# Three fixed PSUM slots, a reordered attention cycle, and the maximum rows of two score blocks on four row groups

## The chip, the core and the metric

The kernel runs on one core of a Trainium2 chip. The metric is device microseconds (us) of one execution. Three runs of the kernel before gave 2082.76, 2087.42 and 2087.95 us; the median is 2087.42. Engines are named as the profile names them: PE is TensorE with PEld its weight loads, DVE is VectorE, ACT is ScalarE, POOL is GpSimd, SP is SyncE.

## What is computed

A small transformer layer: cross-attention of 512 queries over 8192 context rows, then causal self-attention, then a mixture of experts. The change touches only the cross-attention, which is

```python
q = layernorm(x) @ Wq            # 512 x 1024: 16 heads of 64
k = ctx_768 @ Wk                 # 8192 x 1024, context rows have 384 features
v = ctx_768 @ Wv
sim = einsum('bhid,bhjd->bhij', q, k) * 64 ** -0.5
x = x + softmax(sim) @ v @ Wo + bo
```

## The kernel before

`cross_attention` goes over 8 pairs of heads (two heads fill 128 partitions) and, in each pair, over 32 blocks of 256 keys: 256 cycles `c`, with `p, j = at_pair(c)` the pair and the block in it. All factors are split into a high and a low float16 half, so that a product takes three matmuls. What PE does in `cycle(c)` (L426) is, in order:

- `scores(c, n, W)` (L341) for the two halves n of the block: scores of 128 keys by 512 queries of both heads, three pairs of matmuls (L347, L349, L351), one of each pair on partitions 0 to 63 and one on 64 to 127, and a fourth pair (L353) that adds the negative maximum row of each head: `ONE` holds 64.0 in one partition per head and `MR` the row itself, so this pair multiplies one live row and 63 rows of zeros.
- `maxima` (L332), twice: scores of high halves alone, 128 queries by 512 keys, for a block 35 cycles ahead; DVE reduces them (`reduce_maxima`, L596), and from the reductions of a whole pair of heads comes its maximum row.
- `weigh(2c-3)` and `weigh(2c-2)` (L366): 24 matmuls each, the probabilities times the values of the cycle before, added up in the PSUM tensor `O`.
- `project_keys` (L306), 9 matmuls for a block 38 cycles ahead, and `project_values` (L319), 18 matmuls for the next cycle.

ACT takes the exponentials of both halves (`exp`, L523), rounds the keys to float16 (`keys_high`, L495) and the probabilities (`probabilities_high`, L530). POOL takes the low half of the probabilities (L294), which `weigh` waits for with `pl_ready`. DVE takes the low half of the keys (`keys_low`, L570), the values (`values`, L583) and the maxima. The weights of the next pairs are split at j = 12 and j = 20 (`weights_high` on ACT, `w_low` on DVE, L559), the maximum of the next pair is closed at j = 28 (`whole_maximum`, L603), turned into a row by PE at j = 30 (`max_row`, L355) and set into `MR` by DVE (`set_rows`, L613); the sums of the finished pair are divided at j = 1 (`normalise`, L623).

PSUM has eight banks. `O` takes two, and three slots of two banks are shared by scores, maxima and projections. `role(i, c)` turns them by one every cycle: slot 0 of the cycle holds the first scores and then the second maxima, slot 1 the second scores and then keys and values, slot 2 the first maxima. Every engine has its instructions in a written order, and semaphores alone tie the engines together. Keys are projected in cycles up to 217 (256 - 38), maxima in cycles up to 220.

Of the kernel before, what the change touches and what calls it, by code (L numbers as in the profile page):

```python
# [21 lines left out]
P = 128  # L22
# [11 lines left out]
DH = 64  # L34
# [83 lines left out]
def cross_attention(nc, a, keep):  # L118
# [20 lines left out]
    with ExitStack() as ctx:  # L139
# [47 lines left out]
        def role(i, c):  # L187

            return slot[(i - c) % S_SLOTS]
# [4 lines left out]
        def has_v(c):  # L194
            return 0 <= c + 1 < BLOCKS
# [24 lines left out]
        with nc.Block() as block:  # L220
# [50 lines left out]
            @block.gpsimd  # L271
            def _(pool):
                nc.gpsimd.memset(keep.ident[:], 0.0).then_inc(ident_set, 1)
                nc.gpsimd.memset(keep.ident16[:], 0.0).then_inc(ident_set, 1)
                pool.wait_ge(ident_set, 2)
                for m in (keep.ident, keep.ident16):
                    nc.gpsimd.affine_select(out=m[:], in_=m[:], compare_op=ALU.not_equal, fill=1.0, base=0,
                                            pattern=[[-1, P]], channel_multiplier=1).then_inc(ident_set, 1)
                nc.gpsimd.memset(ONE[:], 0.0).then_inc(consts_set, 1)
                nc.gpsimd.memset(MR[:], 0.0).then_inc(consts_set, 1)  # L280
                nc.gpsimd.memset(VT[:, :, :, DH:DH + 1], KV_SCALE).then_inc(consts_set, 1)
                pool.wait_ge(consts_set, 3)
                for _, rows in halves():
                    nc.gpsimd.memset(ONE[rows.start:rows.start + 1], M_UNIT).then_inc(consts_set, 1)

                pool.wait_ge(consts_set, 5)
                for b in range(NBLOCK):
                    pool.wait_ge(ctx_hi, b + 1)
                    pool.wait_ge(ctx_up, b + 1)
                    nc.gpsimd.tensor_tensor(C[:, b, 1], keep.ctx_raw[:, b + RAW_AHEAD], C[:, b, 0],  # L290
                                            ALU.subtract).then_inc(ctx_lo, 1)
                for k in range(2 * BLOCKS):
                    pool.wait_ge(ph_ready, k + 1)
                    nc.gpsimd.tensor_tensor(PL[:, k % P_RING], p32[:, k % P32_RING], ph[:, k % P_RING],  # L294
                                            ALU.subtract).then_inc(pl_ready, 1)

            @block.tensor
            def _(pe):
# [42 lines left out]
                def scores(c, n, W):  # L341
# [43 lines left out]
                def early_cycle(c):  # L385

                    if has_m(c):
                        for n in range(2):
                            unit = 2 * (c + M_AHEAD) + n
                            if unit < 2:  # L390
                                pe.wait_ge(q_hi, 1)
                            pe.wait_ge(k_hi, (unit // 4) * 2 + 2)
                            if unit >= 3:
                                pe.wait_ge(m_red, unit - 2)
                            if c == -1 and n == 1:
                                pe.wait_ge(mr_set, 1)
                            maxima(unit, role(2 + n, c))
                    if has_r(c):
                        pe.wait_ge(m_red, 2 * (c + M_AHEAD) + 1)
                        max_row(0, role(2, c))  # L400
# [10 lines left out]
                    if has_v(c):  # L411
                        pe.wait_ge(m_red, 2 * (c + M_AHEAD))
                        project_values(c + 1, role(1, c)[:, 1])
# [12 lines left out]
                def cycle(c):  # L426
                    p, j = at_pair(c)
                    if has_s(c):
# [3 lines left out]
                        if has_m(c - 1):  # L432
                            pe.wait_ge(m_red, 2 * (c - 1 + M_AHEAD) + 1)
                        else:
                            pe.wait_ge(v_done, c)
                        if has_r(c - 1):
                            pe.wait_ge(mr_set, p + 2)
                        scores(c, 0, role(0, c))
                        if has_m(c - 1):
                            pe.wait_ge(m_red, 2 * (c - 1 + M_AHEAD) + 2)  # L440
                        else:
                            pe.wait_ge(exp_done, 2 * c - 1)
                        scores(c, 1, role(1, c))
                    if has_m(c):
                        pe.wait_ge(k_lo, min(c + K_AHEAD, BLOCKS))
                        pe.wait_ge(v_done, c + 1)
                        maxima(2 * (c + M_AHEAD), role(2, c))
                        pe.wait_ge(exp_done, 2 * c + 1)
                        maxima(2 * (c + M_AHEAD) + 1, role(0, c))
                    if c >= 2:  # L450
                        weigh(2 * c - 3)
                    if j != 1 and 1 <= c <= BLOCKS:
                        weigh(2 * c - 2)
                    if has_r(c):
                        if has_m(c):
                            pe.wait_ge(m_red, 2 * (c + M_AHEAD) + 1)
                        else:
                            pe.wait_ge(v_done, c + 1)
                        max_row(p + 1, role(2, c))
                    if has_k(c) or has_v(c):  # L460
                        pe.wait_ge(exp_done, 2 * c + 2)
                    if has_k(c):
                        project_keys(c + K_AHEAD, role(1, c)[:, 0])
                    if has_v(c):
                        project_values(c + 1, role(1, c)[:, 1])
                    if j == 1 and c <= BLOCKS:
                        weigh(2 * c - 2)

                pe.wait_ge(consts_set, 5)
# [6 lines left out]
            def _(act):  # L476
# [59 lines left out]
                def cycle(c):  # L536
                    exp(2 * c, role(0, c))
                    exp(2 * c + 1, role(1, c))
                    probabilities_high(2 * c)
                    if has_k(c):  # L540
                        keys_high(c + K_AHEAD, role(1, c)[:, 0])
# [14 lines left out]
            def _(dve):  # L556
# [56 lines left out]
                def set_rows(p, W):  # L613

                    dve.wait_ge(r_filled, p + 1)
                    if p == 0:
                        dve.wait_ge(consts_set, 5)
                    for h in range(2):
                        i = nc.vector.tensor_scalar(MR[h * DH:h * DH + 1, p % 2, :], W[0:1, h, :], -1.0, P_SHIFT,  # L619
# [13 lines left out]
                def early_cycle(c):  # L633
                    g = c + K_AHEAD
                    if has_m(c):
                        for n in range(2):
                            reduce_maxima(2 * (c + M_AHEAD) + n, role(2 + n, c))
# [7 lines left out]
                    row_and_weights(c)  # L645

                def row_and_weights(c):
# [3 lines left out]
                    if has_r(c):  # L651
                        set_rows(p + 1, role(2, c))
                    weights_low(c)

                def cycle(c):
                    p, j = at_pair(c)
                    if c >= 1 and has_k(c - 1):
                        keys_low(c - 1 + K_AHEAD, role(1, c - 1)[:, 0])
                    if has_v(c - 1):
                        values(c, role(1, c - 1)[:, 1])  # L660
                    if has_m(c):
                        reduce_maxima(2 * (c + M_AHEAD), role(2, c))
# [4 lines left out]
                    row_and_weights(c)  # L667
# [735 lines left out]
```

## Time and profile before

| what | value |
|---|---|
| median of three runs | 2087.42 us |
| the profiled execution | 2086.07 us, span 2084.3 us |
| mean granted TensorE clock | 0.973 |
| PE, ACT, DVE, POOL busy | 93 %, 63 %, 58 %, 56 % of the span |
| first and last exponential of cross-attention start at | 146 and 1677 us |
| longest waits in it | POOL for ACT's probabilities 476.1 us, ACT's keys for PE 297.9 us, DVE's maxima for PE 251.9 us |

An engine's busy share says how full it is, not what sets the end. The table of waits says for which instruction an engine stood idle; idle time of an engine that is not the bound costs nothing. A timeline row gives start, length, engine, line, what is written from what, the number of instructions merged in the row, and in brackets the idle time before it with what ended it. Matmuls are pipelined: one of 512 columns takes 0.38 us from start to end, but the next can start 0.22 us after it.

### The profile page before, as it was taken

To read this page: it belongs to the slowest core of one execution; us is meant where nothing else is said; L and a number is where in the kernel's file an instruction comes from. 1 tells how busy PE (TensorE), PEld (TensorE's weight loads), DVE (VectorE), ACT (ScalarE), POOL (GpSimd) and SP (SyncE) were. 2 spreads that over 40 slices of the span, in tenths; PEclk is the share of its full clock that TensorE was granted. 3 is DMA by queue.
4 is the path that set the end of the run, shared out by engine and by line. 5 is a ranking of instruction groups with operands and counts; after the bars stand their busy time and mean duration, and the time that the engine had idled before them with its cause. 6 is when DMAs were issued, how large, how long until landed. Compare 5 with 4: busy or idle time off the path is not lost. (4 is left out here: it accounts for less than half of the span.)

```text
span 2084.3 us, 59712 instructions
## 1 busy us (share of the span) xinstructions
PE 1938.7 (93%) x26364; PEld 1291.2 (62%) x26364; DVE 1202.6 (58%) x1758; ACT 1312.4 (63%) x1603; POOL 1172.1 (56%) x576
## 2 busy tenths in 40 slices
PE   6879999999999999999999999999999987768998
PEld 3446666766766676667666766776677753454444
DVE  5885656656655665566566666665531126576453
ACT  5647666666676666666667666666788825564442
POOL 4426667666676666666666766766789940120000
PEclk9999999999999999999999999999999999788999
DMA  6300000000000000000000000000003100004310
GB/s 213 106 5 2 6 6 2 2 6 6 3 2 6 6 2 6 6 2 3 6 6 2 2 6 2 2 2 2 2 23 103 39 2 18 4 2 142 121 60 21
DMA packets 32172, 49.83 MB, mean 24 GB/s; under 512 B 2728, under 2 KB 18216, under 8 KB 31920
## 3 DMA queue, kind: packets, MB, share of 16 engines
q1 hardware_dynamic: 31920, 46.06, 6.9%
q8 instruction: 208, 3.41, 0.7%
q14 instruction: 44, 0.36, 0.1%
HBM read 43.96 MB, written 1.05 MB: 22 GB/s over the span
## 5 line engine op out<-in xcount | busy, mean ns | idle before, releaser
L294 POOL TENSOR_TENSOR pl<-p,ph 128x1024 f16<-128x1024 f32 x512 | 1089.2, 2131 | 476.1 <-ACT ph L534 476.1
L600 DVE TENSOR_REDUCE cmx<-slot 128x2 f32<-128x1024 f32 x512 | 603.7, 1221 | 251.9 <-PE slot L337 251.9
L527 ACT ACTIVATE p<-slot 128x1024 f32<-128x1024 f32 x512 | 496.4, 1021 | 167.3 <-PE slot L353 167.3
L534 ACT ACTIVATE ph<-p 128x1024 f16<-128x1024 f32 x512 | 535.5, 1054 | 0.0
L377 PEld LDWEIGHTS pv<-vt,ph 128*128 128x128 f16 x4096 | 378.5, 97 | 71.3 <-issue 52.5
L377 PE MATMUL pv<-vt,ph 128*128 128x65 f16 x4096 | 413.6, 195 | 3.0 <-POOL pl L294 3.0
L379 PE MATMUL pv<-vt,ph 128*128 128x64 f16 x4096 | 412.0, 196 | 0.0
L381 PE MATMUL pv<-vt,pl 128*128 128x65 f16 x4096 | 410.6, 194 | 0.0
L381 PEld LDWEIGHTS pv<-vt,pl 128*128 128x128 f16 x4096 | 383.2, 100 | 0.0
L379 PEld LDWEIGHTS pv<-vt,ph 128*128 128x128 f16 x4096 | 382.6, 98 | 0.0
L326 PE MATMUL slot<-w_hl,store 128*128 128x128 f16 x4608 | 299.6, 219 | 0.3 <-ACT p L527 0.3
L326 PEld LDWEIGHTS slot<-w_hl,store 128*128 128x128 f16 x4608 | 276.9, 98 | 5.8 <-ACT p L527 0.5
L498 ACT ACTIVATE k_high<-slot 128x256 f16<-128x256 f32 x218 | 83.7, 384 | 297.9 <-PE slot L314 297.9
L314 PE MATMUL slot<-store,w_hl 128*128 128x256 f16 x1962 | 253.1, 275 | 1.0 <-ACT p L527 1.0
L337 PE MATMUL slot<-k_high,queries_then_o 64*128 64x512 f16 x1024 | 194.2, 384 | 57.3 <-DVE vt L593 31.5
L573 DVE SCALAR_TENSOR_TENSOR k_low<-slot,k_high 128x256 f16<-128x256 f32 x218 | 92.3, 423 | 202.7 <-ACT k_high L498 201.9
L347 PE MATMUL slot<-queries_then_o,k_high 64*128 64x512 f16 x1024 | 196.9, 381 | 0.4 <-DVE max_rows L619 0.4
L353 PE MATMUL slot<-max_rows,unit_rows 64*128 64x512 f16 x1024 | 194.2, 376 | 0.0
L349 PE MATMUL slot<-queries_then_o,k_low 64*128 64x512 f16 x1024 | 194.2, 376 | 0.0
L351 PE MATMUL slot<-queries_then_o,k_high 64*128 64x512 f16 x1024 | 194.2, 376 | 0.0
L591 DVE TENSOR_SCALAR vt<-slot 128x256 f16<-128x256 f32 x256 | 109.0, 426 | 147.1 <-PE slot L326 147.0
L314 PEld LDWEIGHTS slot<-store,w_hl 128*128 128x128 f16 x1962 | 178.5, 99 | 21.2 <-ACT p L527 1.6
(180 smaller groups left out, 1723.9 us busy)
## 6 DMA issues: line engine op xcount, KB each, us to landing
store<-in_ctxT SPq DMA_DIRECT2D x32, 384.0 KB, 3.8
store<-in_L_ffn_w_in SPq DMA_DIRECT2D x8, 1024.0 KB, 7.5
store<-in_L_ffn_w_out SPq DMA_DIRECT2D x8, 1024.0 KB, 5.5
store<-in_L_xattn_Wo SPq DMA_DIRECT2D x1, 2048.0 KB, 9.0
w_raw<-in_wk_pairs SPq DMA_DIRECT2D x8, 192.0 KB, 2.4
w_raw<-in_wv_pairs SPq DMA_DIRECT2D x8, 192.0 KB, 2.3
p<-in_x SPq DMA_DIRECT2D x1, 1024.0 KB, 5.5
k_high<-in_L_xattn_Wq SPq DMA_DIRECT2D x1, 1024.0 KB, 9.0
```

The costliest lines, as they stand in the source:

```text
L294: nc.gpsimd.tensor_tensor(PL[:, k % P_RING], p32[:, k % P32_RING], ph[:, k % P_RING], ALU.subtract).then_inc(pl_ready, 1)
L314: i = nc.tensor.matmul(W[:, 0:BLOCK], w_hl[:, p % 2, 0, w, k, :], C[:, b, z, k, :], start=(k == 0 and (w, z) == (0, 0)), stop=(k == CT - 1 ...
L326: i = nc.tensor.matmul(W[:, n * P:(n + 1) * P], C[:, b, z, k, n * P:(n + 1) * P], w_hl[:, p % 2, 1, w, k, :], start=(k == 0 and (z, w) == ...
L337: i = nc.tensor.matmul(W[:, h, :], Q[rows, p, 0, q * P:(q + 1) * P], KH[rows, k_cols(p * NBLOCK + 2 * g, 2 * BLOCK)], start=True, stop=True)
L347: nc.tensor.matmul(W[:, h, :], KH[rows, cols], Q[rows, p, 0, :], start=True, stop=False)
L349: nc.tensor.matmul(W[:, h, :], KL[rows, cols], Q[rows, p, 0, :], start=False, stop=False)
L377: nc.tensor.matmul(O_view[:, h, q, :], ph[:, k % P_RING, cols], v[:, h, 0:DH + 1], start=(kb == 0 and q == 0), stop=False, skip_group_chec ...
L379: nc.tensor.matmul(O_view[:, h, q, 0:DH], ph[:, k % P_RING, cols], v[:, h, DH + 1:VW], start=False, stop=False, skip_group_check=True)
L381: i = nc.tensor.matmul(O_view[:, h, q, :], PL[:, k % P_RING, cols], v[:, h, 0:DH + 1], start=False, stop=(kb == 2 * NBLOCK - 1), skip_grou ...
L527: nc.scalar.activation(p32[:, k % P32_RING], W[:].rearrange("p h n -> p (h n)"), ACT.Exp, scale=EXP_SCALE).then_inc(exp_done, 1)
L534: nc.scalar.activation(ph[:, k % P_RING], p32[:, k % P32_RING], ACT.Copy).then_inc(ph_ready, 1)
L600: nc.vector.tensor_reduce(cmx[:, p % 2, :, 2 * (b % 2) + unit % 2, b // 2], W[:], X_AXIS, ALU.max).then_inc(m_red, 1)
```

## The change

The slots get fixed roles: `SA` the first scores, then keys and values; `SB` the second scores, then the maximum row; `MAX` both maxima. The parts of a cycle are put in another order on PE, ACT and DVE, and the values of a block are projected in its own cycle. The fourth pair of matmuls of each half leaves `scores`, which becomes `products`, and `subtract_maxima` adds the rows of both halves and both heads by four matmuls of 32 partitions each, which start at partitions 0, 64, 32 and 96. For this `ONE` and `MR` hold their row in four partitions rather than two, and `set_rows` writes four.

```diff
-        def role(i, c):
-            return slot[(i - c) % S_SLOTS]
+        SA, SB, MAX = slot
+        def early_slot(unit):
+            return slot[unit % S_SLOTS]
...
-                    for h, rows in halves():
-                        i = nc.tensor.matmul(W[:, h, :], ONE[rows, :], MR[rows, p % 2, :], start=False, stop=True)
-                    i.then_inc(s_ready, 1)
+                def subtract_maxima(c):
+                    p, _ = at_pair(c)
+                    for n, W in enumerate((SA, SB)):
+                        for h, rows in halves():
+                            quarter = slice(rows.start + n * 32, rows.start + n * 32 + 32)
+                            i = nc.tensor.matmul(W[:, h, :], ONE[quarter, :], MR[quarter, p % 2, :], start=False,
+                                                 stop=True)
+                        i.then_inc(s_ready, 1)
...
                 def cycle(c):
                     p, j = at_pair(c)
+                    unit = 2 * (c + M_AHEAD)
+                    if has_m(c):
+                        pe.wait_ge(k_hi, (unit // 4) * 2 + 2)
+                        pe.wait_ge(m_red, unit)
+                        maxima(unit, MAX)
                     if has_s(c):
...
+                        pe.wait_ge(exp_done, 2 * c)
+                        products(c, 1, SB)
+                        if has_k(c - 1):
+                            pe.wait_ge(k_lo, c + K_AHEAD)
+                        pe.wait_ge(v_done, c)
+                        products(c, 0, SA)
+                        subtract_maxima(c)
                     if has_m(c):
+                        pe.wait_ge(m_red, unit + 1)
+                        maxima(unit + 1, MAX)
+                    if 1 <= c <= BLOCKS:
+                        weigh(2 * c - 2)
+                    if has_v(c):
                         pe.wait_ge(exp_done, 2 * c + 1)
+                        if has_k(c):
+                            project_keys(c + K_AHEAD, SA[:, 0])
+                        project_values(c, SA[:, 1])
                     if has_r(c):
+                        pe.wait_ge(exp_done, 2 * c + 2)
+                        max_row(p + 1, SB)
+                    if 1 <= c <= BLOCKS:
+                        weigh(2 * c - 1)
...
+                    exp(2 * c, SA)
+                    exp(2 * c + 1, SB)
+                    if has_k(c):
+                        keys_high(c + K_AHEAD, SA[:, 0])
                     probabilities_high(2 * c)
-                    if has_k(c):
-                        keys_high(c + K_AHEAD, role(1, c)[:, 0])
                     probabilities_high(2 * c + 1)
...
-                    for h in range(2):
-                        i = nc.vector.tensor_scalar(MR[h * DH:h * DH + 1, p % 2, :], W[0:1, h, :], -1.0, P_SHIFT,
+                    for row in range(0, P, 32):
+                        i = nc.vector.tensor_scalar(MR[row:row + 1, p % 2, :], W[0:1, row // DH, :], -1.0, P_SHIFT,
                                                     ALU.mult, ALU.add)
                     i.then_inc(mr_set, 1)
...
                     if has_o(c):
                         normalise(p - 1)
                     if has_m(c):
-                        reduce_maxima(2 * (c + M_AHEAD) + 1, role(0, c))
-                    row_and_weights(c)
+                        reduce_maxima(2 * (c + M_AHEAD), MAX)
+                        reduce_maxima(2 * (c + M_AHEAD) + 1, MAX)
+                    if has_k(c):
+                        keys_low(c + K_AHEAD, SA[:, 0])
+                    if has_v(c):
+                        values(c, SA[:, 1])
+                    row_and_weights(c, SB)
```

In the lists that follow a row is an instruction: its line, what it writes from what, the size, and the semaphores on which it waits. Lines of the change are one to eleven higher than those before.

PE, a cycle in the middle, before: the second scores, both maxima (L337), and the start of `weigh` (L377).

```order
L347 MATMUL slot<-queries_then_o,k_high 128x512 [waits m_red]
L347 MATMUL slot<-queries_then_o,k_high 128x512
L349 MATMUL slot<-queries_then_o,k_low 128x512 x2
L351 MATMUL slot<-queries_then_o,k_high 128x512 x2
L353 MATMUL slot<-max_rows,unit_rows 128x512 x2
L337 MATMUL slot<-k_high,queries_then_o 128x512 [waits v_done,k_lo]
L337 MATMUL slot<-k_high,queries_then_o 128x512
L337 MATMUL slot<-k_high,queries_then_o 128x512 [waits exp_done]
L337 MATMUL slot<-k_high,queries_then_o 128x512
L377 MATMUL pv<-vt,ph 128x65 [waits v_done,pl_ready]
```

PE, the same place in the change: from the first maxima of a cycle (now L339) to the second.

```order
L339 MATMUL slot<-k_high,queries_then_o 128x512 [waits m_red,k_hi]
L339 MATMUL slot<-k_high,queries_then_o 128x512
L349 MATMUL slot<-queries_then_o,k_high 128x512 [waits exp_done]
L349 MATMUL slot<-queries_then_o,k_high 128x512
L351 MATMUL slot<-queries_then_o,k_low 128x512 x2
L353 MATMUL slot<-queries_then_o,k_high 128x512 x2
L349 MATMUL slot<-queries_then_o,k_high 128x512 [waits v_done,k_lo]
L349 MATMUL slot<-queries_then_o,k_high 128x512
L351 MATMUL slot<-queries_then_o,k_low 128x512 x2
L353 MATMUL slot<-queries_then_o,k_high 128x512 x2
L361 MATMUL slot<-max_rows,unit_rows 128x512 x4
L339 MATMUL slot<-k_high,queries_then_o 128x512 [waits m_red]
```

The rows of the maximum stand together as one group of four (L361), the first maxima went ahead of the scores, and the second maxima wait for the reduction of the first.

DVE, the cycle in which the weights of a later pair are split (w_hl), before:

```order
L591 TENSOR_SCALAR vt<-slot 128x4x64 [waits pv_done,v_filled]
L593 SCALAR_TENSOR_TENSOR vt<-slot,vt 128x4x64 [waits v_hi]
L600 TENSOR_REDUCE cmx<-slot 128x2 [waits m_filled] x2
L559 SCALAR_TENSOR_TENSOR w_hl<-w_raw,w_hl 128x384 [waits w_hi_k]
L573 SCALAR_TENSOR_TENSOR k_low<-slot,k_high 128x256 [waits k_hi]
```

DVE, the same in the change:

```order
L592 TENSOR_SCALAR vt<-slot 128x4x64 [waits pv_done,v_filled]
L594 SCALAR_TENSOR_TENSOR vt<-slot,vt 128x4x64 [waits v_hi]
L560 SCALAR_TENSOR_TENSOR w_hl<-w_raw,w_hl 128x384 [waits w_hi_k]
L601 TENSOR_REDUCE cmx<-slot 128x2 [waits m_filled] x2
L574 SCALAR_TENSOR_TENSOR k_low<-slot,k_high 128x256 [waits k_hi]
```

The split of the weights stood ahead of keys and values and behind the reductions; it now stands behind keys and values and ahead of the reductions of the next cycle.

DVE, the cycle in which the maximum row is set (max_rows), before:

```order
L593 SCALAR_TENSOR_TENSOR vt<-slot,vt 128x4x64 [waits v_hi]
L600 TENSOR_REDUCE cmx<-slot 128x2 [waits m_filled] x2
L619 TENSOR_SCALAR max_rows<-slot 1x512 [waits r_filled]
L619 TENSOR_SCALAR max_rows<-slot 1x512
L573 SCALAR_TENSOR_TENSOR k_low<-slot,k_high 128x256 [waits k_hi]
```

DVE, the same in the change:

```order
L592 TENSOR_SCALAR vt<-slot 128x4x64 [waits pv_done,v_filled]
L594 SCALAR_TENSOR_TENSOR vt<-slot,vt 128x4x64 [waits v_hi]
L620 TENSOR_SCALAR max_rows<-slot 1x512 [waits r_filled]
L620 TENSOR_SCALAR max_rows<-slot 1x512 x3
L601 TENSOR_REDUCE cmx<-slot 128x2 [waits m_filled] x2
```

Four rows are set where there were two, and they too went from behind the reductions to a place between the values and the reductions of the next cycle.

## Rows read from the trace of the kernel before

**Rows 1.** Busy time by stretch (us, instructions in brackets), then granted TensorE clock and DMA.

```profile
800.00:1200.00 400.00, 387.82 (x6057) 274.22 (x6055) 246.28 (x337) 270.30 (x324) 271.42 (x128) 0.99 0.02 4
```

**Rows 2.** Timeline of PE, one cycle: start, length, operation, count, idle time before.

```profile
800.77 0.39 PE L347 MATMUL slot<-queries_then_o,k_high 64*128 64x512 f16 x2
...
801.43 0.38 PE L353 MATMUL slot<-max_rows,unit_rows 64*128 64x512 f16 x2
...
802.51 0.81 PE L337 MATMUL slot<-k_high,queries_then_o 64*128 64x512 f16 x4
...
803.25 0.20 PE L377 MATMUL pv<-vt,ph 128*128 128x65 f16 x1
...
804.73 0.38 PE L314 MATMUL slot<-store,w_hl 128*128 128x256 f16 x2
...
806.55 0.33 PE L326 MATMUL slot<-w_hl,store 128*128 128x128 f16 x3
806.81 0.39 PE L347 MATMUL slot<-queries_then_o,k_high 64*128 64x512 f16 x2
```

**Rows 3.** Timeline of PE's weight loads in that cycle, the second maxima.

```profile
802.92 0.10 PEld L337 LDWEIGHTS slot<-k_high,queries_then_o 64*128 64x128 f16 x2 [0.53 <-ACT p L527]
```

**Rows 4.** Timeline of ACT, DVE and POOL in that cycle.

```profile
801.85 1.94 ACT L527 ACTIVATE p<-slot 128x1024 f32<-128x1024 f32 x2 [0.65 <-PE slot L353]
...
807.38 0.42 DVE L593 SCALAR_TENSOR_TENSOR vt<-slot,vt 128x256 f16<-128x256 f32 x1
...
807.32 2.13 POOL L294 TENSOR_TENSOR pl<-p,ph 128x1024 f16<-128x1024 f32 x1 [0.37 <-ACT ph L534]
```

**Rows 5.** Timeline of PE in the experts: from matmuls of 8 partitions to 128.

```profile
1919.41 2.30 PE L1169 MATMUL down<-b_out,gateT 8*128 8x512 f32 x5
1921.65 0.60 PE L1155 MATMUL up<-xT_halves,w_in_halves 128*128 128x512 f16 x2
```

**Rows 6.** Timeline of DVE, POOL and PE where weights are split (cycle 45).

```profile
423.64 2.17 DVE L559 SCALAR_TENSOR_TENSOR w_hl<-w_raw,w_hl 128x384 f16<-128x384 f32 x1 [2.40 <-ACT w_hl L482]
...
423.27 2.13 POOL L294 TENSOR_TENSOR pl<-p,ph 128x1024 f16<-128x1024 f32 x1 [0.38 <-ACT ph L534]
...
427.08 0.64 PE L337 MATMUL slot<-k_high,queries_then_o 64*128 64x512 f16 x4 [2.42 <-DVE vt L593]
```

**Rows 7.** The granted clock behind that wait; ACT's next keys at cycles 13 and 45.

```profile
427.53:430.94 3.41, 3.41 (x54) 3.10 (x53) 2.34 (x2) 0.00 (x0) 1.40 (x1) 0.50 0.05 18
...
230.15 0.38 ACT L498 ACTIVATE k_high<-slot 128x256 f16<-128x256 f32 x1 [3.56 <-PE slot L314]
...
431.78 0.39 ACT L498 ACTIVATE k_high<-slot 128x256 f16<-128x256 f32 x1 [5.06 <-PE slot L314]
```

**Rows 8.** Timeline of DVE and POOL where a pair's maximum is closed.

```profile
1523.38 1.33 DVE L611 TENSOR_SCALAR m<-cm 128x8 f16<-128x8 f32 x1
...
1522.55 4.23 POOL L294 TENSOR_TENSOR pl<-p,ph 128x1024 f16<-128x1024 f32 x2 [0.83 <-ACT ph L534]
```

**Rows 9.** Timeline of DVE and ACT where the maximum row is set.

```profile
336.17 1.37 DVE L619 TENSOR_SCALAR max_rows<-slot 1x512 f16<-1x512 f32 x2 [0.18 <-PE slot L362]
...
332.55 1.94 ACT L527 ACTIVATE p<-slot 128x1024 f32<-128x1024 f32 x2 [0.65 <-PE slot L353]
339.24 1.02 ACT L527 ACTIVATE p<-slot 128x1024 f32<-128x1024 f32 x1 [0.65 <-PE slot L353]
```

**Rows 10.** Timeline of DVE where a finished pair is divided, and the next reduction.

```profile
353.67 0.21 DVE L626 RECIPROCAL rec<-pv 128x8 f32<-128x8 f32 x1
...
354.58 1.22 DVE L600 TENSOR_REDUCE cmx<-slot 128x2 f32<-128x1024 f32 x1
```

**Rows 11.** Timeline of ACT and POOL in a late cycle, without keys and maxima.

```profile
1601.35 1.94 ACT L527 ACTIVATE p<-slot 128x1024 f32<-128x1024 f32 x2 [0.58 <-PE slot L353]
...
1605.77 1.02 ACT L527 ACTIVATE p<-slot 128x1024 f32<-128x1024 f32 x1 [0.58 <-PE slot L353]
...
1604.31 4.23 POOL L294 TENSOR_TENSOR pl<-p,ph 128x1024 f16<-128x1024 f32 x2 [0.18 <-ACT ph L534]
```

More of the change, by code:

```diff
@@ L194, in has_v @@
         def has_v(c):
-            return 0 <= c + 1 < BLOCKS
+            return 0 <= c < BLOCKS
         def has_m(c):
@@ L282, in _ @@
                 pool.wait_ge(consts_set, 3)
-                for _, rows in halves():
-                    nc.gpsimd.memset(ONE[rows.start:rows.start + 1], M_UNIT).then_inc(consts_set, 1)
-                pool.wait_ge(consts_set, 5)
+                for row in range(0, P, 32):
+                    nc.gpsimd.memset(ONE[row:row + 1], M_UNIT).then_inc(consts_set, 1)
+                pool.wait_ge(consts_set, 7)
                 for b in range(NBLOCK):
@@ L339, in maxima, with products @@
                     i.then_inc(m_filled, 1)
-                def scores(c, n, W):
+                def products(c, n, W):
                     p, _ = at_pair(c)
@@ L394, in early_cycle @@
                                 pe.wait_ge(m_red, unit - 2)
-                            if c == -1 and n == 1:
+                            if has_r(c - 1):
                                 pe.wait_ge(mr_set, 1)
-                            maxima(unit, role(2 + n, c))
+                            maxima(unit, early_slot(unit))
                     if has_r(c):
-                        pe.wait_ge(m_red, 2 * (c + M_AHEAD) + 1)
-                        max_row(0, role(2, c))
+                        pe.wait_ge(m_red, 2 * (c + M_AHEAD))
+                        max_row(0, early_slot(2 * (c + M_AHEAD) + 2))
                     g = c + K_AHEAD
@@ L431, in cycle @@
                             pe.wait_ge(q_lo, p + 1)
[L432 to L435, printed above, removed]
+                        if c == 0:
+                            pe.wait_ge(m_red, unit)
                         if has_r(c - 1):
                             pe.wait_ge(mr_set, p + 2)
[L438 to L442, printed above, removed]
@@ L443, in cycle @@
-                        scores(c, 1, role(1, c))
-                    if has_m(c):
-                        pe.wait_ge(k_lo, min(c + K_AHEAD, BLOCKS))
-                        pe.wait_ge(v_done, c + 1)
-                        maxima(2 * (c + M_AHEAD), role(2, c))
-                        pe.wait_ge(exp_done, 2 * c + 1)
[L449 to L453, printed above, removed]
@@ L470, in _ @@
+                pe.wait_ge(consts_set, 7)
                 for c in range(FIRST, 0):
@@ L616, in set_rows @@
                     if p == 0:
-                        dve.wait_ge(consts_set, 5)
-                    for h in range(2):
-                        i = nc.vector.tensor_scalar(MR[h * DH:h * DH + 1, p % 2, :], W[0:1, h, :], -1.0, P_SHIFT,
+                        dve.wait_ge(consts_set, 7)
+                    for row in range(0, P, 32):
+                        i = nc.vector.tensor_scalar(MR[row:row + 1, p % 2, :], W[0:1, row // DH, :], -1.0, P_SHIFT,
                                                     ALU.mult, ALU.add)
@@ L644, in early_cycle, with row_and_weights @@
                         queries_low(Q_AFTER[g], O[:, early_bank(g, 1)])
-                    row_and_weights(c)
-                def row_and_weights(c):
+                    row_and_weights(c, early_slot(2 * (c + M_AHEAD) + 2))
+                def row_and_weights(c, W):
                     p, j = at_pair(c)
@@ L651, in row_and_weights @@
                     if has_r(c):
-                        set_rows(p + 1, role(2, c))
+                        set_rows(p + 1, W)
                     weights_low(c)
@@ L656, in cycle @@
                     p, j = at_pair(c)
[L657 to L662, printed above, removed]
                     if has_o(c):
```

21 lines of the change are left out of this document (1 added, 20 removed).

## The prediction

> **What bounds the kernel now.** I read the busy table by stretch first: in the middle of cross-attention PE is busy 388 of 400 us, ACT, DVE and POOL 246 to 271 [rows 1]. So the cycle is PE's, and the next view is PE's own timeline. The same instruction returns after 806.81 - 800.77 = 6.04 us [rows 2], the period of nearly every cycle in which keys are projected (218 of 256). It divides so: eight pairs of score matmuls and one of maxima at 0.217 us each (800.77 to 802.51 is eight); a wait of the second maxima until ACT has read the first scores (load at 802.92 behind 0.53 idle [rows 3], where the pair could have come at 802.72); two `weigh` 1.48 (803.25 to 804.73), 0.74 each; keys and values from 804.73 until the last matmul has streamed. That one starts at 806.55 + 0.33 - 0.22 = 806.66 and streams 0.055, so keys and values are 1.985. The next instruction, on 64 rows rather than 128, starts 0.095 later, and on the way back the same: the maxima of 802.92 have streamed at 803.15, `weigh` begins at 803.25. A change of matmul shape thus costs PE 0.10 us of standing still.
>
> Then I looked for cycles that last longer. Thirteen hold a split of weights: DVE sits behind ACT's and POOL's work, and PE idles 2.42 us for the values [rows 6]. After eight of the thirteen the clock fell to 0.50 (1.2 GHz) for 3.41 us, and ACT got its next keys 5.06 - 3.56 = 1.50 us later than where it stayed [rows 7]. The thirteen cost 13 x 2.4 + 8 x 1.5 = 43.5 us. Seven cycles set a maximum row: 339.24 - 332.55 = 6.69, 0.65 over the period [rows 9]. Late cycles without keys take 1605.77 - 1601.35 = 4.42 [rows 11].
>
> **The steady cycle.** Per cycle the change takes away one pair-time of 0.217: four matmuls on four row groups stand for two pairs. The trace shows pairs on two row groups side by side (two matmuls merged in 0.38 us [rows 2]); that four run side by side it does not show, so the group costs between 0.217 and 0.434. I take 0.217, as the pair is the nearest row. But the group is of another shape than what stands around it. Every such change in this trace costs 0.10: both above, and in the experts, where the last of five 8-row matmuls starts at 1921.12, has streamed at 1921.55, and the 128-row matmul comes at 1921.65 [rows 5]. No row shows 64 to 32 rows, so each of the two new changes costs 0 to 0.10; I take 0.10. The page "TensorEngine Tiling (Array Packing)" of the Trainium skill, Key Properties under Tiling Modes, says that changing the tiling mode, not merely the tile, drains the engine; the trace agrees with 0.10 us at each change. By that rule the sum is the one below, and if the rule did not reach from 64 to 32 rows, the cycle would be 0.10 shorter.
>
> The new wait: keys wait for the exponential of `SA`, which now starts only after all products and the group. From the group's start 0.42 passes until ACT starts (801.43 to 801.85) and 1.07 until PE may go on (801.85 to 802.92) [rows 2 to 4], 1.49 in all. Meanwhile PE does the group 0.22, a change 0.10, second maxima 0.22, a change 0.10 and one `weigh` 0.74, 1.38. So the second change is hidden and PE idles 0.11. From keys to keys: keys and values 1.985, `weigh` 0.74, change 0.10, first maxima and products 7 x 0.217 = 1.52, change 0.10, group to keys 1.49: **5.94**, against 6.04. 218 x 0.10 = 22 us gained.
>
> Is another engine later? With the start of keys as 0: DVE's values end at 807.80 - 804.73 = 3.07 [rows 2, 4]; the first maxima start at 2.825 and end 0.39 later, so the first reduction starts at 3.25 and, at 1.22 [rows 10], ends at 4.47. The second maxima need it at 4.76: 0.3 to spare. POOL starts its first low half at 807.32 - 804.73 = 2.59, ends at 4.72, the second at 6.85; the two `weigh` come at 5.08 and 7.92. No other engine is late, but DVE's reserve is small, and four things now stand in it.
>
> **Weight splits.** `w_low` moves between the values and the next reduction. Its length of 2.17 [rows 6] ends 0.41 after the POOL instruction that ran beside it (425.40 and 425.81). In the change that instruction ends at 4.72, so `w_low` ends at 5.13, the reduction at 6.35, PE gets on at 6.41 and reaches keys 0.22 + 0.10 + 0.74 later at 7.47, not 5.94: 1.53 lost. 13 x 1.53 = 20 for 43.5: 23.5 us gained, if the clock stays up in the shorter waits.
>
> **Closing the maximum.** The small L611 also outlasts POOL's instruction (1523.38 + 1.33 = 1524.71, POOL's first of two at 1522.55 + 2.13 = 1524.68 [rows 8]). Before, that cost nothing. Now it ends at 4.75, the reduction at 5.97, keys at 7.09: 1.15 lost in six cycles, 7 us.
>
> **Setting the rows.** Two take 1.37 [rows 9], four 2.76. They start behind the values at 3.1 and end at 5.86; the products of `SB` wait for them, then six pairs and a change bring the group at 7.3 rather than 4.45: 2.85 for 0.65, seven times: 15.5 us lost. PE idles 2.2 us there, near the 2.42 after which the clock fell eight times in thirteen; at that rate four of seven cost 1.5 each, 6 us. Before the first cycle the same two rows more cost 1.5.
>
> **Dividing a pair** (0.91 to the next reduction [rows 10]) now stands ahead of both reductions: it starts at 3.07, the reduction ends at 5.2, keys at 6.32: 0.38, six times, 2 us.
>
> **The late cycles.** In 35 of them PE has little work, and the second `weigh` waits for POOL. From the first exponential to the end of the second low half it takes 1604.31 + 4.23 - 1601.35 = 7.19 [rows 11], and the exponential starts 0.42 behind the group: 7.61, some 0.05 until PE goes on (an estimate, as at the splits), `weigh` 0.74, change 0.10, six pairs 1.30, change 0.10: 9.90 from a group to the one two cycles later, 4.95 a cycle for 4.42. 35 x 0.53 = 18.5 us lost. The three cycles between, with maxima and no keys, stay at 5.06.
>
> **Sum.** -22 - 23.5 + 7 + 15.5 + 6 + 1.5 + 2 + 18.5 = +5 us. From the profiled execution's own 2086.07 this gives **2091 us**; that execution lies 1.35 below the median of the three runs. About 0.3% (6 us) is what a measurement of this kernel can tell from no change; the forecast is no change, from 2078 to 2102, the bounds of the clock (0 or 7 falls on the rows, as many as four more on the splits) and some 0.03 us a cycle on the steady sum.
>
> **Rivals.**
> - *The step to 32 rows is free.* Then 0.10 goes from the cycle, 218 x 0.10 + 35 x 0.05 = 24 us: 2067. Against it speak the three kinds of change in the trace that all cost 0.10.
> - *The four do not run side by side* (the change doesn't do what it says): the group takes 0.434, PE's work 1.60, and passes the 1.49 of the exponential; 0.11 a cycle, 24 us slower: 2115. It decides as soon as the group takes over 0.33. For it: no row shows four; against it: each of the pairs on two groups starts together.
> - *POOL takes its next instruction ahead of DVE's `w_low`*, whenever that is ready. Then the split waits 2.13 more, 13 x 2.13 = 28: 2119. Against it: at 1524.7 DVE's small instruction ended 0.03 after POOL's first, while a second followed at once [rows 8]. The Trainium skill's page "SBUF — State Buffer", section "SBUF: two separate sides", has DVE and GpSimd share a port pair as an exclusive lock that the first to start keeps for its whole instruction; by that rule alone a POOL instruction queued first would win and give this rival's time. The one case in the trace went to DVE.
> - *The clock also falls after the splits.* 13 x 1.5 = 20 us: 2111. PE idles 1.5 us there and not 2.4, which speaks against it.
>
> **How the numbers follow.** The forecast 0.47, the free step 0.15, no four side by side 0.13, POOL first 0.08, the clock 0.10, something I did not see 0.07. The forecast's own range puts 0.06 of its chance over 0.3% faster, 0.28 within and 0.13 slower. Faster: 0.06 + 0.15 + 0.05 of the unseen = 0.26. Within: 0.28 + 0.04 of the clock and the unseen = 0.32. Slower: the rest, 0.42. Leaving 2 in 10 outside, the range reaches from just under the free step to just short of the 2115: 2065 to 2114.
>
> **What would show it.** Right: the period in the middle 5.94, the group of four inside one 0.38 us stretch 0.10 behind its predecessor's stream, PE's keys waiting for ACT 0.1 us each cycle, `w_low` cycles 1.5 long of it, row cycles 2.85, late cycles 4.95. Wrong: a period of 5.85 (free step) or 6.05 (no four), a reduction that the second maxima wait for in every cycle, or `w_low` lasting over 2.2 us.

## The result and the profile after

| | before | after |
|---|---|---|
| median of 15 runs each, side by side | 2084.17 us | 2090.0 us |
| ratio after / before, 95% interval | | 1.0025 [1.0017, 1.0033] |
| the profiled execution | 2086.07, span 2084.3 | 2088.82, span 2087.0 |
| mean granted clock | 0.973 | 0.978 |
| from the first exponential of the first cycle to that of the last | 1530.2 us | 1531.8 us |

The change makes the kernel 0.25% slower, which is under the 0.3% that the prediction set as the bound of no change (the interval reaches to 0.33%). Its likeliest single case was no change, at 2091 us; over all its cases it gave "slower" a larger chance (0.42) than "within 0.3%" (0.32). Under the small difference lie large terms of both signs, and the rows show nearly each of them.

The middle of cross-attention, busy time of PE, PEld, DVE, ACT, POOL, then granted clock (answers to [rows 1]):

```profile
800.00:1200.00 400.00, 387.24 (x6184) 276.80 (x6180) 256.43 (x347) 275.28 (x329) 274.26 (x130) 1.00 0.02 4
```

PE still fills the stretch: 6184 matmuls stand in it for 6057, in the same busy time. One cycle of PE after the change, with the load (PEld) that ends its wait, and ACT and DVE beside it (answers to [rows 2 to 4]):

```profile
803.48 0.39 PE L339 MATMUL slot<-k_high,queries_then_o 64*128 64x512 f16 x2
...
804.78 0.38 PE L353 MATMUL slot<-queries_then_o,k_high 64*128 64x512 f16 x2
805.10 0.39 PE L361 MATMUL slot<-max_rows,unit_rows 32*128 32x512 f16 x4
805.42 0.39 PE L339 MATMUL slot<-k_high,queries_then_o 64*128 64x512 f16 x2
805.75 0.20 PE L386 MATMUL pv<-vt,ph 128*128 128x65 f16 x1
...
806.46 0.19 PE L390 MATMUL pv<-vt,pl 128*128 128x65 f16 x1
...
806.60 0.11 PEld L316 LDWEIGHTS slot<-store,w_hl 128*128 128x128 f16 x2
806.61 1.16 PE L316 MATMUL slot<-store,w_hl 128*128 128x256 f16 x9
```

```profile
803.91 1.23 DVE L601 TENSOR_REDUCE cmx<-slot 128x2 f32<-128x1024 f32 x1 [0.18 <-PE slot L339]
805.86 1.23 DVE L601 TENSOR_REDUCE cmx<-slot 128x2 f32<-128x1024 f32 x1 [0.72 <-PE slot L339]
...
805.53 1.94 ACT L528 ACTIVATE p<-slot 128x1024 f32<-128x1024 f32 x2 [1.42 <-PE slot L361]
```

Read it from the group of four (L361). Four matmuls lie in one stretch of 0.39 us, so they stream side by side. The last pair before them starts at 804.78, and the group 0.32 later, not 0.217: 0.10 of standing still ahead of it. The maxima behind it again come 0.32 later, not 0.217: another 0.10. `weigh` has streamed by 806.49 and the keys, which are of the same shape, start at 806.61, 1.51 behind the group. The exponential of `SA` started at 805.53 and at 1.02 us ends at 806.55, so PE waits 0.12 for ACT. The period, the median of 216 distances between the first exponentials of cycles, is 5.957 (before 6.043).

### The profile page after: what moved, and what is told of

Read it like the earlier page. It is cut to its first block and busy times, and to the rows that moved or that the text cites. A ratio compares the mean times of both kernels' runs of the same rounds, so it can differ in the third digit from the quotient of the medians.

```text
span 2087.0 us, 59950 instructions
## 1 busy us (share of the span) xinstructions
PE 1926.0 (92%) x26364; PEld 1282.9 (61%) x26364; DVE 1223.2 (59%) x1774; ACT 1312.7 (63%) x1603; POOL 1166.9 (56%) x578
## 3 DMA queue, kind: packets, MB, share of 16 engines
q8 instruction: 208, 3.41, 0.7%
## 5 line engine op out<-in xcount | busy, mean ns | idle before, releaser
L601 DVE TENSOR_REDUCE cmx<-slot 128x2 f32<-128x1024 f32 x512 | 623.7, 1224 | 193.1 <-PE slot L339 192.9
L535 ACT ACTIVATE ph<-p 128x1024 f16<-128x1024 f32 x512 | 510.9, 1049 | 0.0
L386 PE MATMUL pv<-vt,ph 128*128 128x65 f16 x4096 | 432.5, 194 | 14.0 <-POOL pl L296 13.4
L388 PE MATMUL pv<-vt,ph 128*128 128x64 f16 x4096 | 430.8, 195 | 0.0
L390 PE MATMUL pv<-vt,pl 128*128 128x65 f16 x4096 | 428.2, 192 | 0.0
L339 PE MATMUL slot<-k_high,queries_then_o 64*128 64x512 f16 x1024 | 197.7, 387 | 47.8 <-DVE cmx L601 43.3
L339 PEld LDWEIGHTS slot<-k_high,queries_then_o 64*128 64x128 f16 x1024 | 49.2, 93 | 128.9 <-DVE cmx L601 78.2
```

The source lines that it names most:

```text
L339: i = nc.tensor.matmul(W[:, h, :], Q[rows, p, 0, q * P:(q + 1) * P], KH[rows, k_cols(p * NBLOCK + 2 * g, 2 * BLOCK)], start=True, stop=True)
L386: nc.tensor.matmul(O_view[:, h, q, :], ph[:, k % P_RING, cols], v[:, h, 0:DH + 1], start=(kb == 0 and q == 0), stop=False, skip_group_chec ...
L388: nc.tensor.matmul(O_view[:, h, q, 0:DH], ph[:, k % P_RING, cols], v[:, h, DH + 1:VW], start=False, stop=False, skip_group_check=True)
L390: i = nc.tensor.matmul(O_view[:, h, q, :], PL[:, k % P_RING, cols], v[:, h, 0:DH + 1], start=False, stop=(kb == 2 * NBLOCK - 1), skip_grou ...
L535: nc.scalar.activation(ph[:, k % P_RING], p32[:, k % P32_RING], ACT.Copy).then_inc(ph_ready, 1)
L601: nc.vector.tensor_reduce(cmx[:, p % 2, :, 2 * (b % 2) + unit % 2, b // 2], W[:], X_AXIS, ALU.max).then_inc(m_red, 1)
```

## Experiments

All kernels are changes to the kernel after, but for e7; all ratios are against runs of the kernel before on the same chip, whose medians were 2083.2, 2084.4 and 2083.0 us in the three groups (e1 to e4; e5 to e8; e9). A row cycle is one in which a maximum row is set, a split cycle one that a split of weights delays, a closing one in which a pair's maximum is closed.

**e1: the four matmuls of 32 rows made two pairs of 64 again**, in the same place, with two rows set. Slots and order stay as after.

```diff
-    quarter = slice(rows.start + n * 32, rows.start + n * 32 + 32)
-    i = nc.tensor.matmul(W[:, h, :], ONE[quarter, :], MR[quarter, p % 2, :], ...)
+    i = nc.tensor.matmul(W[:, h, :], ONE[rows, :], MR[rows, p % 2, :], ...)
...
-for row in range(0, P, 32):
-    i = nc.vector.tensor_scalar(MR[row:row + 1, p % 2, :], W[0:1, row // DH, :], ...)
+for h in range(2):
+    i = nc.vector.tensor_scalar(MR[h * DH:h * DH + 1, p % 2, :], W[0:1, h, :], ...)
```

> The changed kernel with the maximum rows added by two pairs of 64-row matmuls again, and two rows set instead of four; order, slots and waits as changed. My theory: the group of four saves one pair-time (0.22 us) but pays a change of matmul shape on the way to the exponential (0.10), while the pair-time saved lies beside ACT's exponential anyway. Without the group the first exponential starts 0.10 earlier, PE's work beside it is 0.43 + 0.22 + 0.10 + 0.74 = 1.49, just as long as the way over ACT, so the steady period falls from 5.96 to 5.84 us: 218 x 0.11 = 24 us. Two rows less to set: products of the second block wait 1.4 us less in seven cycles, about 9 us, and the clock does not fall there, 4 us. Together about 38 us faster than the changed kernel, near 2052. Rival: the group of four is worth its pair-time; then the period rises to about 6.06 and the kernel is some 10 us slower than the changed one in spite of the rows.

2049.99 us, ratio 0.9848 [0.9831, 0.9864]. The period is 5.85, a row cycle takes 7.23 (8.73 after), and no clock fall stands in cross-attention. PE's cycle in it:

```profile
806.62 0.38 PE L353 MATMUL slot<-queries_then_o,k_high 64*128 64x512 f16 x2
806.84 0.59 PE L360 MATMUL slot<-max_rows,unit_rows 64*128 64x512 f16 x4
807.27 0.38 PE L339 MATMUL slot<-k_high,queries_then_o 64*128 64x512 f16 x2
...
808.34 1.16 PE L316 MATMUL slot<-store,w_hl 128*128 128x256 f16 x9
```

The pairs come 0.22 behind the products, with no halt, and take 0.43 in place of 0.32. Yet the keys again start 1.50 behind the group: ACT sets that, and the longer group stands beside ACT's work, where PE had waited 0.12 anyway. What is gone is the halt ahead of the group, on the way to the exponential: 0.104 a cycle. So the part that gave the change its name costs 40 us (2090.0 - 2050.0); what gains is what is left of the change, the slots and the order.

**e2 and e3: the price of a change of rows by itself.** Each half's maximum goes right behind its own products, in e2 as a pair of 32 rows, in e3 as a pair of 64 (with two rows set). The number of matmuls is the same; e2 has four changes between 64 and 32 rows in a cycle, e3 none.

```diff
 products(c, 1, SB)
+subtract_maxima(c, 1, SB)
...
 products(c, 0, SA)
-subtract_maxima(c)
+subtract_maxima(c, 0, SA)
```

> The changed kernel with its group of four torn in two pairs of 32-row matmuls, each right behind the products of its block (both exponentials still wait for the last). Per cycle one pair-time more on the way to the exponential (0.22) and two changes of shape more (32 to 64 behind the first pair, 64 to 32 ahead of the second). If each change between 64 and 32 rows costs 0.10: period 5.96 + 0.22 + 0.20 = 6.37 us. If such a change is free: 6.17. Read beside the next run, which has the same order with 64-row pairs and so none of the three changes: difference 0.30 per cycle, or zero.

> The same order as the run before, with 64-row pairs (and two rows set). No change of shape lies between the products and the pairs: period 5.96 + 0.22 - 0.10 = 6.07 us by my theory, 0.30 less than with 32-row pairs. If changes between 64 and 32 rows cost nothing, both runs have the same period in the middle, near 6.17.

2180.13 and 2094.09 us, one run each; the periods are 6.384 and 6.067. PE in e2, then in e3:

```profile
806.77 0.39 PE L360 MATMUL slot<-max_rows,unit_rows 32*128 32x512 f16 x2
807.09 0.39 PE L349 MATMUL slot<-queries_then_o,k_high 64*128 64x512 f16 x2
```

```profile
807.30 0.38 PE L359 MATMUL slot<-max_rows,unit_rows 64*128 64x512 f16 x2
807.51 0.38 PE L349 MATMUL slot<-queries_then_o,k_high 64*128 64x512 f16 x2
```

From the pair to the next product it is 0.32 with 32 rows and 0.21 with 64. Three of the four changes lie on PE's path to the keys (the fourth is hidden beside ACT as in the kernel after): 0.317 / 3 = 0.106 each. The free step from 64 to 32 rows is excluded.

**e4: what stood ahead of the reductions moved behind them.** `w_low` and the closing of the maximum run behind the reductions of the next cycle.

```diff
 def row_and_weights(c, W):
...
-    weights_low(c)
+    if c < 0:
+        weights_low(c)
...
     reduce_maxima(2 * (c + M_AHEAD) + 1, MAX)
+    if c >= 1:
+        behind_reductions(c - 1)
```

> The changed kernel with DVE's splits of later weights and its closing of a pair's maximum moved behind the two reductions of the next cycle, where DVE has some 1 us free and POOL is between two instructions. My theory: these cost PE 1.43 us in each of 13 cycles and 1.03 in each of 6 because they stand, behind POOL's instruction, ahead of the reduction that the second maxima wait for; both fall to zero, 25 us less, near 2065, and the granted clock is as it was. Rival: the cost is the instruction's length wherever it stands on DVE (1.23 us); then it turns into a wait for keys and values and no more than 5 us is gained.

2064.88 us, ratio 0.9915 [0.9899, 0.9932]. Split and closing cycles now last 5.96, so 13 x 1.43 + 6 x 1.03 = 25 us went, as expected. The mean granted clock was as before the edit (0.977 for 0.978), but the clock fell in six of the seven row cycles, for three in the kernel after. DVE and POOL of one split cycle:

```profile
417.17 1.23 DVE L601 TENSOR_REDUCE cmx<-slot 128x2 f32<-128x1024 f32 x1 [0.72 <-PE slot L339]
418.31 0.89 DVE L560 SCALAR_TENSOR_TENSOR w_hl<-w_raw,w_hl 128x384 f16<-128x384 f32 x1
419.53 0.42 DVE L574 SCALAR_TENSOR_TENSOR k_low<-slot,k_high 128x256 f16<-128x256 f32 x1 [0.33 <-ACT k_high L499]
...
414.57 4.22 POOL L296 TENSOR_TENSOR pl<-p,ph 128x1024 f16<-128x1024 f32 x2 [1.74 <-ACT ph L535]
```

`w_low` ends at 419.20, 0.33 ahead of the keys that DVE waits for anyway.

**e5: e1, but with four rows set** (the edit is shown against e1). This parts the price of the four rows from that of the four matmuls.

```diff
-for h in range(2):
-    i = nc.vector.tensor_scalar(MR[h * DH:h * DH + 1, p % 2, :], W[0:1, h, :], ...)
+for row in range(0, P, 32):
+    i = nc.vector.tensor_scalar(MR[row:row + 1, p % 2, :], W[0:1, row // DH, :], ...)
```

> The first experiment (two 64-row pairs) with four rows set instead of two; the two rows more meet zeros and change no result. My theory: setting four rows is what lengthens seven cycles and lets the clock fall there. With four, the products of the second block wait 1.4 us longer: those cycles go from 7.23 to 8.6 us, 10 us in all, and the granted clock falls to 0.50 behind two to four of the seven, as it did behind none with two rows: 2063 or so. Rival: the row cycles are long because of PE's own eight small matmuls and their changes of shape; then they stay at 7.23.

2063.37 us, one run, 13.4 over e1. A row cycle takes 8.62, 1.39 more than with two rows, about the time of two of the four instructions (2.75 us for four). One of seven row cycles lost the clock (10.10); two to four were expected. So of e1's 40 us about 13 are the two rows more, and some 27 the group of four, of which the period gives 218 x 0.104 = 23.

**e6: the lag of `weigh` given back to the late cycles** (from cycle 221, `weigh` runs one half later, as before the change).

```diff
-if 1 <= c <= BLOCKS:
+if c > LAGS:
+    weigh(2 * c - 3)
+if (c >= LAGS and j != 1 and c <= BLOCKS) or 1 <= c < LAGS:
     weigh(2 * c - 2)
```

> The changed kernel with one thing other: from cycle 221 on, where no maxima are left, weigh takes the probabilities half a cycle later and both stand ahead of the values, as in the kernel before. My theory: these cycles last 4.95 us because the second weigh waits for POOL's second low half of the cycle before; with the lag only the first is waited for, 5.57 us behind its group, and the second weigh stands 1.06 behind the next: 4.51 a cycle, 34 x 0.45 = 15 us less, near 2075. Rival: late cycles are bound by the values' wait for the exponential; then PE's way is 4.74 a cycle and 7 us are gained, or with the weighs in that wait none is left and POOL's own pair, 4.18, sets it.

2080.07 us, ratio 0.9976 [0.9967, 0.9986]: the sign was right, the size was not (10 us under the kernel after, 15 expected). The late period is 4.71, not 4.51. PE and DVE in a late cycle:

```profile
1622.35 0.38 PE L354 MATMUL slot<-queries_then_o,k_high 64*128 64x512 f16 x2
1622.95 0.39 PE L350 MATMUL slot<-queries_then_o,k_high 64*128 64x512 f16 x2 [0.23 <-DVE vt L599]
```

```profile
1622.01 0.43 DVE L597 TENSOR_SCALAR vt<-slot 128x256 f16<-128x256 f32 x1 [3.83 <-PE slot L329]
1622.47 0.42 DVE L599 SCALAR_TENSOR_TENSOR vt<-slot,vt 128x256 f16<-128x256 f32 x1
```

Between the products of `SB` and those of `SA` PE waits 0.39 beyond the spacing of 0.217, until DVE has read the values: they lie in `SA`, which the next products want. The wait for POOL was gone, and this one stood behind it. Without it 4.71 - 0.39 = 4.32 would be left.

**e7: the kernel before, with one call moved:** the low half of the weights a cycle later, when ACT has long made the high half.

```diff
-                    weights_low(c)
+                    weights_low(c if c < 0 else c - 1)
```

> The kernel before with one call moved: DVE's split of later weights comes one cycle later, behind the reductions of the next cycle; all else is as before. My theory: the reorder's largest gain, 25 us, was not its order but that the split no longer stood ahead of keys and values behind ACT's last instruction of the cycle. Here the split starts at 805.3 on the clock of the cycle shown, ends behind POOL's instruction at 807.4, keys and values follow, and the next maxima come 0.15 us late instead of 2.4; no fall of the clock: 13 x 0.15 + 0 for 43.5, near 2042. Rival: the wait for POOL comes back as a wait of the maxima for the values of over 1 us; then 2055 or more.

2042.19 us, ratio 0.9799 [0.9783, 0.9815]. All thirteen split cycles last 6.04, and no clock fall stands between them. DVE in the cycle that answers to [rows 6]:

```profile
419.48 1.22 DVE L600 TENSOR_REDUCE cmx<-slot 128x2 f32<-128x1024 f32 x1
420.62 2.15 DVE L559 SCALAR_TENSOR_TENSOR w_hl<-w_raw,w_hl 128x384 f16<-128x384 f32 x1
422.69 0.41 DVE L573 SCALAR_TENSOR_TENSOR k_low<-slot,k_high 128x256 f16<-128x256 f32 x1
```

`w_low` is as long as before, but starts right behind the reduction, where it had waited 2.40 for ACT, and fills time in which DVE would have stood. This one line gains 42 us; of the 43 that the splits cost, the whole change had taken 24.

**e8: all of it together** (e1, e4, e6, and the maximum row between keys and values, with its rows set ahead of the values).

```diff
 project_keys(c + K_AHEAD, SA[:, 0])
+if has_r(c):
+    pe.wait_ge(exp_done, 2 * c + 2)
+    max_row(p + 1, SB)
 project_values(c, SA[:, 1])
```

> The changed kernel with four corrections: two 64-row pairs and two rows; splits and closing behind the reductions; the maximum row made between keys and values and set ahead of the values on DVE; the lag of weigh in the last 35 cycles. If the terms add up: 2050 of the first experiment, less 25 for splits and closing, less 34 x 0.48 = 16 for the late cycles (4.43 each, PE's own work), less 7 x 0.7 = 5 for the rows: near 2004. If they hide one another, more; a rival is that DVE, with no reserve left, makes a wait of its own, 2015 or more.

2013.58 us, ratio 0.9656 [0.9640, 0.9672]; near 2004 was expected. Period 5.85, row cycles 6.53, splits and closings 5.85; but late cycles take 4.81 and not 4.43, because the same wait of 0.39 for the values in `SA` stands in each:

```profile
1561.47 0.38 PE L354 MATMUL slot<-queries_then_o,k_high 64*128 64x512 f16 x2
1562.08 0.39 PE L350 MATMUL slot<-queries_then_o,k_high 64*128 64x512 f16 x2 [0.23 <-DVE vt L598]
```

**e9: e8, with the values of the late cycles in `MAX`**, which holds no maxima by then. The waits that go with the slot move too: late products of `SA` no longer wait for the values to be read, and late values no longer for the exponential but for `MAX` to be read.

```diff
+def values_slot(c):
+    return (SA if c < LAGS else MAX)[:, 1]
...
-project_values(c, SA[:, 1])
+project_values(c, values_slot(c))
```

> The version with two pairs of 64 rows, the moved split and closing, the moved row and the lag of weigh, and in addition: from cycle 221 on, when MAX holds no maxima any more, the values are projected into MAX[:, 1] and no longer into SA[:, 1]. Theory: late cycles take 4.81 because PE waits 0.39 in each between the products of SB and of SA until DVE has read the values out of SA. With the values in MAX that wait is gone: PE's own work of 4.42 is left and the late period is 4.43 as in the kernel before, 34 x 0.38 = 13 us less, 2013.6 - 13 = about 2000. Rival: behind that wait stands another (POOL's two low halves 4.23, or the exponentials that the next products of SB wait for), and the period stays between 4.6 and 4.81: 2007 to 2014.

2003.43 us, ratio 0.9619 [0.9603, 0.9635], the fastest of all. Products now follow each other without a halt, and the late period is 4.41:

```profile
1560.88 0.38 PE L357 MATMUL slot<-queries_then_o,k_high 64*128 64x512 f16 x2
1561.10 0.38 PE L353 MATMUL slot<-queries_then_o,k_high 64*128 64x512 f16 x2
...
1562.17 1.94 ACT L540 ACTIVATE p<-slot 128x1024 f32<-128x1024 f32 x2 [0.59 <-PE slot L364]
...
1566.58 1.94 ACT L540 ACTIVATE p<-slot 128x1024 f32<-128x1024 f32 x2 [0.58 <-PE slot L364]
```

The cause named at e6 is thus shown by taking it away. First to last exponential is 12.75 us shorter than in e8; 34 x 0.39 would be 13.3. The medians lie 10.2 apart.

## Why the prediction came out as it did

| term of the sum, us | predicted | measured |
|---|---|---|
| steady cycle | -22 | -18.7 (218 x 0.086) |
| weight splits | -23.5 | -24.4 (43.0 to 13 x 1.43) |
| closing | +7 | +6.2 (6 x 1.03) |
| setting the rows | +15.5 | +14.9 (7 x 2.13) |
| clock falls on the rows | +6 (4) | +4.3 (3) |
| dividing | +2 | +1.6 (6 x 0.27; a seventh lies in a late cycle) |
| late cycles | +18.5 | +17.2 |
| before the first cycle | +1.5 | +0.2 (+1.0 in e6) |

Without the last line the terms make +1.1 us between the first and the last cycle, and the trace has +1.6; the rest lies in cycles 0 and 1, which did not get shorter like the others (5.50 and 5.97 for 5.17 and 5.90). The spans differ by 2.7: to the 1.6 come a start 1.2 earlier and a stretch behind cross-attention 2.3 longer, where the code is the same. Over the eleven profiles here that stretch lasts from 404.8 to 410.3 us, and in e6 408.0, so it is scatter. The medians differ by 5.8, the two profiled executions by 2.75: the one before lies 1.9 above its median, the one after 1.2 below. That the sum of +5 came so near the medians is thus in part luck; its terms between the first and the last cycle are what the rows bear out.

**The steady cycle** came out by its own steps: side by side, two changes of 0.10, the second hidden, PE waiting 0.12 (0.11 forecast). The period is 5.957 for 5.94, as the way from the group over ACT to the keys takes 1.51 for 1.49; over 218 cycles this is the largest miss in the table, 3.3 us. On the rule cited from "TensorEngine Tiling (Array Packing)" in the Trainium skill, that a change of the tiling mode drains the engine, the traces agree for 64 and 32 rows too: 0.106 each by e2 and e3. Two rivals fall: the free step by e2, the four not side by side by the row of L361.

**Splits and closing.** The split cycle 416.00 (PE's keys) to 423.40 of the kernel after (answers to [rows 6]):

```profile
418.60 4.53 POOL L296 TENSOR_TENSOR pl<-p,ph 128x1024 f16<-128x1024 f32 x2 [1.74 <-ACT ph L535]
...
419.91 1.23 DVE L560 SCALAR_TENSOR_TENSOR w_hl<-w_raw,w_hl 128x384 f16<-128x384 f32 x1 [0.83 <-ACT w_hl L483]
421.07 1.21 DVE L601 TENSOR_REDUCE cmx<-slot 128x2 f32<-128x1024 f32 x1
...
422.34 0.39 PE L339 MATMUL slot<-k_high,queries_then_o 64*128 64x512 f16 x2 [1.50 <-DVE cmx L601]
```

From the keys, `w_low` ends at 5.14 (forecast 5.13), the reduction at 6.28 (6.35), PE gets on at 6.34 (6.41). The loss was put 0.10 (splits) and 0.12 (closing) too high; at the splits 0.07 of it is that the reduction starts 0.07 before the recorded end of `w_low`, which the sum had left out. No clock fall followed a split, so that rival falls. The rival of POOL going first falls as well: `w_low` ends 0.41 behind POOL's first instruction, and it is POOL's second that came 0.31 late (4.53 for 4.22).

**The rows.** Four took 2.75 (forecast 2.76):

```profile
926.69 2.75 DVE L620 TENSOR_SCALAR max_rows<-slot 1x512 f16<-1x512 f32 x4
...
927.16 0.39 PE L339 MATMUL slot<-k_high,queries_then_o 64*128 64x512 f16 x2
929.50 0.39 PE L349 MATMUL slot<-queries_then_o,k_high 64*128 64x512 f16 x2 [1.95 <-DVE max_rows L620]
```

The first maxima have streamed at 927.16 + 0.22 = 927.38, so PE stands 2.12 (2.2 forecast); the bracket counts from their recorded end, 1.95. The row cycle is 8.73 long, 2.77 over the period (2.85). The clock fell in three of seven (four forecast), each time to 1.2 GHz for 3.4 us, as here. That the count came near is luck: with the same halt e5 has one fall and e4 six.

```profile
730.60:734.00 3.40, 3.40 (x18) 0.81 (x14) 1.08 (x1) 0.31 (x1) 0.88 (x1) 0.51 0.00 0
```

**Late cycles** take 4.76 and 5.15 us in turn, mean 4.955 (4.95 forecast). The named wait stands in the rows (answers to [rows 11]): the second `weigh` of a cycle waits for POOL.

```profile
1600.46 4.22 POOL L296 TENSOR_TENSOR pl<-p,ph 128x1024 f16<-128x1024 f32 x2 [0.92 <-ACT ph L535]
...
1604.74 0.10 PEld L386 LDWEIGHTS pv<-vt,ph 128*128 128x128 f16 x1 [0.35 <-POOL pl L296]
```

**The step that missed** is "before the first cycle the same two rows more cost 1.5". After the change, then before:

```profile
131.25 0.17 DVE L612 TENSOR_SCALAR m<-cm 128x8 f16<-128x8 f32 x1
...
139.42 0.61 PE L339 MATMUL slot<-k_high,queries_then_o 64*128 64x512 f16 x4 [3.99 <-DVE max_rows L620]
...
144.97 1.94 ACT L528 ACTIVATE p<-slot 128x1024 f32<-128x1024 f32 x2 [1.31 <-PE slot L361]
```

```profile
132.64 0.17 DVE L611 TENSOR_SCALAR m<-cm 128x8 f16<-128x8 f32 x1
...
146.16 1.02 ACT L527 ACTIVATE p<-slot 128x1024 f32<-128x1024 f32 x1 [0.48 <-PE slot L353]
```

PE does stand 3.99 for the rows there. But from the closing of the first maximum (131.25) to the first exponential (144.97) it is 13.72, against 13.52 before: 0.2 more, not 1.5. Profiles with the same code up to there have 13.70 (e4) and 14.54 (e6), and 13.51 for the code before (e7). The sum had left out what the change takes from this stretch: the maximum row is formed right behind its reduction, so that DVE starts to set the rows 5.27 behind the closing and not 7.17. Of these 1.90 the two rows more take 1.39 back. The way from the rows to the exponential takes another 0.71 (5.70 for 4.99), although the values of block 0, 1.4 us of PE's time ahead of the first products before, are now projected in their own cycle: the products of both halves and the group now stand ahead of that exponential.

The clock is in these numbers too: it stood at 1.2 GHz from 137.39 for 6.83 us before, and from 140.14 for 3.41 us after. With two rows (e1) the stretch is 11.67 and the clock did not fall in it; with four rows in e5 it is 13.40, with a fall. So two rows more and a fall together cost 1.7 to 2.1 there, 1.39 of it the setting; what the fall alone costs is not shown. The absolute start cannot be used: it is 144.97 here and 147.45 in e6.

## What to carry to other kernels

Before matmuls are packed on more row groups, count the changes of rows that the group makes with its neighbours: here it saved 0.217 us of streaming and made two changes of 0.106. The 0.11 us by which it was shorter stood beside ACT's work and was worth nothing, while the halt ahead of it stood on the way to the exponential. Before a cycle is rebuilt, look for the one instruction that makes an engine late in a few cycles: a single moved call gained 42 us where the rebuilt cycle gained nothing. Behind each wait that is taken away ask for the next one in the same cycle, here a buffer that was about to be written again.

## What the runs showed of the hardware that was not expected

- The clock after a halt of some 2.1 us, at the same place in the program, is not repeatable: it fell in three of seven row cycles after the change, six of seven in e4, one of seven in e5. The kernel after and e6 have the same code up to cycle 220, and it fell in cycles 30, 94 and 190 of the one and 30 and 126 of the other. In the kernel after it never fell after the waits of 1.10 and 1.50 at closings and splits. What decides it stays open.
- `w_low`, where it meets POOL's low half, ends 0.41 us behind the end of POOL's running instruction whenever it started: it took 0.89 in e4, 1.23 after and 2.15 in e7, but 0.55 in the first cycles, where that POOL instruction does not run. This agrees with the exclusive lock that the Trainium skill's page "SBUF — State Buffer" describes in "SBUF: two separate sides". In the thirteen splits after the change ACT had finished the input of POOL's next instruction 0.44 before `w_low` started, and DVE still had the next turn. The small instruction of a closing, L612, ended 0.03 and not 0.41 behind POOL's.
